# Attention and mixture-of-experts layer on one core: value matmuls issued in two places of a step instead of four

**Profiler page.** How to read it: one execution, slowest core, us unless ns; L and a number is a source line. 1 busy time by engine, 2 the same in 40 slices (tenths; PEclk the granted TensorE clock), 3 DMA queues, 4 the chain that set the end, 5 groups by cost and what they waited for, 6 DMA issues and landing times.

```text
span 828.9 us, 20452 instructions
## 1 busy us (share of the span) xinstructions
PE 724.8 (87%) x6316; PEld 476.9 (58%) x6316; DVE 603.0 (73%) x1556; ACT 477.8 (58%) x933; POOL 354.1 (43%) x584
## 2 busy tenths in 40 slices
PE   3899999999999999999999999998889869979900
PEld 2466656566666666666666656664557546657700
DVE  3887878888888878888788888886497995332141
ACT  2476667776676776777766777666536414543300
POOL 3144334443344443444433444335214367754534
PEclk9999999999999999999999999999989989999955
DMA  3303311111111111111111111110102105334420
GB/s 99 111 14 112 99 37 33 32 38 53 36 32 32 32 54 41 32 32 32 51 44 32 32 32 44 51 26 13 39 28 88 39 26 146 118 94 137 122 72 30
DMA packets 67666, 45.87 MB, mean 55 GB/s; under 512 B 8264, under 2 KB 60026, under 8 KB 67632
## 3 DMA queue, kind: packets, MB, share of 16 engines
q1 hardware_dynamic: 65584, 41.65, 18.1%
q0 software_dynamic: 2048, 3.80, 1.4%
HBM read 22.87 MB, written 14.31 MB: 45 GB/s over the span
## 4 chain that ended last, share of the span: by engine, by line
PE 48%; DVE 29%; issue 13%; POOL 5%; DMA 2%; ACT 1%; SPq 1%; DVEq 1%; POOLq 0%; ACTq 0%
PE bank L622 8%; DVE part_max L1163 7%; PE bank L637 6%; PE bank L662 5%; PE bank L677 5%; PE bank L640 3%; PE bank L900 2%; PE bank L649 2%; PE bank L886 2%; PE bank L599 2%; PE bank L726 2%; PE bank L600 2%; PE bank L681 2%; DVE row_max L1163 2%; DVE rot L1097 2%
## 5 line engine op out<-in xcount | busy, mean ns | idle before, releaser
L1526 POOL TENSOR_SCALAR_AFFINE_SELECT probs<-probs 128x256 f32<-128x256 f32 (+1 forms) x384 | 188.3, 491 | 331.3 <-ACT probs L934 324.9
L934 ACT ACTIVATE probs<-bank 128x512 f32<-128x512 f32 x384 | 226.0, 599 | 81.9 <-PE bank L662 76.0
L1163 DVE TENSOR_REDUCE part_max<-bank 128x4 f32<-128x512 f32 x256 | 175.8, 687 | 54.7 <-PE bank L637 31.5
L637 PE MATMUL bank<-KM,QS 128*128 128x512 bf16 x384 | 147.5, 384 | 13.1 <-DVE part_max L1163 9.3
L662 PE MATMUL bank<-QS,KM 128*128 128x256 bf16 (+1 forms) x1024 | 141.8, 246 | 2.6 <-ACT probs L934 1.8
L662 PEld LDWEIGHTS bank<-QS,KM 128*128 128x128 bf16 x1024 | 86.1, 98 | 65.8 <-ACT probs L934 4.3
L1163 DVE TENSOR_REDUCE row_max<-bank 128x4 f32<-128x512 f32 x128 | 87.5, 683 | 20.4 <-PE bank L640 20.4
L640 PE MATMUL bank<-mask_neg,ident_bf 128*128 128x512 bf16 x256 | 97.3, 380 | 0.0
L677 PE MATMUL bank<-probs,V 128*32 128x256 f32 x1024 | 81.8, 391 | 0.0
L622 PE MATMUL bank<-parts,sel 128*128 128x256 bf16 x384 | 71.0, 276 | 0.0
L816 PE MATMUL bank<-fw,KM 128*128 128x128 f32 x512 | 63.6, 284 | 4.7 <-DVE resid L1318 3.2
(11 more groups left out here) (185 smaller groups left out, 1178.0 us busy)
## 6 DMA issues: line engine op xcount, KB each, us to landing
KM<-KS SPq DMA_DIRECT2D x128, 64.0 KB, 2.0
x_in<-in_L_attn_x SPq DMA_DIRECT2D x32, 128.0 KB, 2.2
x_res<-in_L_attn_x SPq DMA_DIRECT2D x32, 128.0 KB, 2.3
x_rows<-x SPq DMA_DIRECT2D x32, 128.0 KB, 1.9
x_in<-x_rows SPq DMA_DIRECT2D x16, 256.0 KB, 3.0
out<-y_out SPq DMA_DIRECT2D x16, 256.0 KB, 2.4
w<-in_L_ffn_W SPq DMA_DIRECT2D x16, 256.0 KB, 3.0
slot_inputs<-empty_slots SPq DMA_DIRECT2D x4, 322.5 KB, 2.8
```

The costliest lines, as they stand in the source:

```text
L637: mm = pe.matmul(max_ring[i % 2][:, :], QS[m.par][:, j, qb * P:(qb + 1) * P], KM[m.par][:, :, j, kb * P:(kb + 1) * P], start=True, stop=(q ...
L934: act.activation(probs[:, i, :], score_ps[i % 2][:, :], ACT.Exp, scale=SCALE).then_inc(p_sb, 1)
L1163: dve.tensor_reduce(to, max_ring[i % 2][:, :].rearrange("p (g k) -> p g k", k=P), AX.X, ALU.max).then_inc(max_rd, 1)
L1526: pool.affine_select(out=diag, in_=diag, pattern=[[0, heads], [1, P]], compare_op=ALU.is_ge, fill=0.0, base=0, channel_multiplier=-1).then ...
```

**Starting point.**

| | before |
|---|---|
| measured, median of 3 | 833.84 us |
| profiled execution, span | 828.9 us |
| PE / PE weight load | 724.8 us (87%) / 476.9 us (58%) |
| DVE | 603.0 us (73%) |
| ACT | 477.8 us (58%) |
| GpSimd (POOL) | 354.1 us (43%) |
| chain that ended last | PE 48%, DVE 29%, issue 13%, POOL 5% |
| 200 to 400 us: PE, DVE, ACT busy | 194.4, 167.6, 140.0 us of 200 |
| granted PE clock, 200 to 400 us | 1.00 |

**Computes.**

```python
x = _layernorm(x + attn(x)); x = _layernorm(x + moe_ffn(x))

def attn(x):                      # 16 heads of 8, causal
    Q, K, V = proj(Wq, bq), proj(Wk, bk), proj(Wv, bv)
    Q, K = _apply_rope(Q, cos, sin), _apply_rope(K, cos, sin)
    scores = einsum('bhqd,bhkd->bhqk', Q, K) / sqrt(8)
    scores = where(causal, scores, -1e10)
    att = softmax(scores, axis=-1)
    y = einsum('bhqk,bhkd->bhqd', att, V)      # the matmuls that the change moves
    return einsum('bth,oh->bto', y.reshape(B, T, H), Wo) + bo
```

**Change tried.** PE issues `value(0)` directly before `value(1)`, after score group 8, instead of after score group 5; and `value(2)` directly before `value(3)`, after the last maximum group, instead of after maximum group 9. All matmuls, semaphores and the programs of the other engines stay as they are.

```diff
                 maximum(3)
                 score(5)
-                value(0)
                 maximum(4)
                 score(6)
                 maximum(5)
                 score(7)
                 maximum(6)
                 score(8)
+                value(0)
                 value(1)
                 maximum(7)
                 score(9, 10)
@@
                 keys(1)
                 maximum(9)
-                value(2)
                 queries(0)
                 maximum(10)
                 if w is not None:
                     route(w)
                 queries(1)
                 maximum(11)
+                value(2)
                 value(3)
```

**After the run.** The kernel now needs 1.6% more time.

The changed kernel takes 845.16 us (median of 4 runs, 844.22 to 846.71) against 832.65 us for the kernel before on the same chips (831.04 to 833.98): 1.0165 times as long, 95% interval 1.0137 to 1.0193. 847 us was forecast, 837 to 854 us as the range.

The account below looks back on a forecast made before the run. Attention steps were taken as bounded alternately by DVE and by PE alone. A loss of 0.55 less 0.1, 0.45 us a step in some 30 of 32 sequences, added 13.5 us to 833.8: about 847 us, range 837 to 854 (8 in 10).

Parts of the forecast that it names:

- Head tile 0 comes out of a stretch where DVE sets the pace, and goes into PE's own.: Attention stage: moving tile 0's value matmuls adds 0.79 us to PE's stretch; where it left, PE only waits longer for DVE.
- Head tile 2 comes out of the same stretch: PE's own stretch: removing tile 2 takes off 0.79 us, cancelling tile 0's addition, with perhaps 0.1 us saved at the joins.
- Behind the last maximum PE has 0.17 us to spare: Before the shift matmuls: tile 2 fills 0.17 us idle and moves them 0.62 us back, less if two tiles cost under 1.58 us.
- The value bias add moves back by 0.7 us: On DVE, the add waits for the value projection, 0.7 us later, query shifts behind it; DVE's busy stretch starts 0.5-0.6 us later.
- The sum.: Whole step: 0.55 us less 0.1 us for the joins, 0.45 us a step in some 30 of 32 sequences, 13.5 us.
- The way to the other side: Step end: earlier last maximum makes later shift matmuls free, joins save 0.2 us a step, 828 us; over 0.3% faster: 0.10.

**Why the direction and the size came out as forecast, and which terms did not.**

The main cause: a step of this pipeline has a stretch in which PE waits for DVE and a stretch in which everything waits for PE, and the change puts one head tile's value matmuls into the second and moves another one behind the last maximum, where the next step's start waits for it. The first move costs 0.49 us a step and the second gives back 0.14 us; a step went from 17.42 to 17.78 us. With head tile 0 moved alone the kernel took 845.4 us, 1.5% more than before; with head tile 2 moved alone it took 828.56 us, 0.47% less. So the loss comes from head tile 0. In the steady steps the two add up to 0.35 us of the change's 0.36, and 0.36 us over 32 sequences is 11.5 us of the 12.5 us measured. In the times of whole kernels +12.1 and -4.7 us make only 7.4 us. A part of that gap is in two early steps of the changed kernel's trace, where PE waits 1.28 and 1.92 us for DMA and before 1.38 us once; the rest is open.

Point by point:

- **Head tile 0 comes out of a stretch where DVE sets the pace, and goes into PE's own.** Right. In the changed kernel PE waits 0.64 us for DVE before maximum group 5 and 0.36 us before maximum group 6, where in the kernel before it waited 0.28 us, before maximum group 6 alone; so nothing is won where the tile left. With tile 0 moved alone, the stretch from maximum group 6, where PE's own part of a step begins, to the last maximum took 7.61 us instead of 7.13, and the rest of the step stayed within 0.01 us.
- **Head tile 2 comes out of the same stretch, so tiles 0 and 2 cancel there, but for 0.1 us saved at the joins, where a group of value matmuls meets the groups beside it.** Right in kind, +0.48 and -0.79 us when moved alone, but the saving was too small: with both, the stretch got 0.29 us shorter. Tiles 0 and 1 in a row take PE 1.44 us instead of 2 x 0.79, 0.14 us less for the one join. And a small wait went that was not seen: in the kernel before, the weight load of the first key placement (the matmuls that bring the next sequence's keys into their layout) waits for a copy on ACT, and with tile 0 ahead of it that copy is done. The row of before:

```profile
305.68 0.10 PEld L622 LDWEIGHTS bank<-k_parts,sel 128*128 128x128 bf16 x1 [0.27 <-ACT parts L952]
```

  From the maximum matmul ahead of it, PE needed 0.82 us to that placement (304.86 to 305.68); in the changed kernel it is 0.66 us (313.54 to 314.20). That is 0.16 us a step.
- **Behind the last maximum PE has 0.17 us to spare, so the shift matmuls, which wait for DVE's result from the row maxima, move back by 0.79 - 0.17 = 0.62 us, less a join.** This is the term that was mis-sized. They moved by 0.31 us. The pair cost 0.65 us more than one tile (1.44 against 0.79), and the room was 0.34 us, not 0.17: from the value projection's start to the shift matmuls it took 0.89 us before (311.53 to 312.42), with the wait for DVE in it, and takes 0.55 us now (302.17 to 302.72). 0.17 us was PE's idle time in the matmul row. The weight load's row of the same place has twice that:

```profile
312.41 0.45 PEld L649 LDWEIGHTS bank<-ident_bf,shift 128*128 128x128 bf16 x8 [0.36 <-DVE shift L1175]
```

  In the matmul row the value projection's 0.71 us reach past the next matmul's start (302.17 + 0.71 = 302.88 us against 302.72 us in the changed kernel), so this row hides a part of a wait, and here the weight load's idle time was the one to take: 0.36 us, for 0.34 us of room. It can also be too much: before the first key placement it was 0.27 us, and the placement came 0.16 us earlier. The Trainium skill ("Perfetto Trace Analysis", Identifying the Most-Contended Engine) says that the matmul busy share is not a good measure of how close PE is to its limit, because pipelined matmuls look smaller in the trace, and advises the busy share of weight loads beside the use of its arithmetic. Taken over from shares of a window to a single wait, that points the same way as the 0.36 us here.
- **The value bias add moves back by 0.7 us, the query shifts with it, and DVE's busy stretch starts 0.5 to 0.6 us later.** Nearly right. Against the last maximum's mask matmul the add starts 0.64 us later (2.60 us behind it, 1.96 us before), and from the shift matmuls to maximum group 6 of the next step it takes 0.34 us more, on top of the 0.31 us ahead of them: 0.65 us. Part of the path was another than the forecast named. The transposes of x share a bank with the projected values and wait until DVE has read them: PE's matmul rows put 0.7 us on this wait over the whole run before, and 6.4 us after. With the values projected into a different bank, this wait went and 0.18 of the 0.34 us came back; the kernel took 839.88 us, 0.9% above before instead of 1.65%. The other 0.16 us is put down to DVE's own order: the query shifts follow the add, and in that run's trace they start 0.20 us later behind the shift matmuls than before, and so does score group 0, which needs them. That is read from the trace; no run took it away. The kernel's wait goes by the bank and not by the columns, of which the two use different halves. The Trainium skill ("PSUM — Partial Sum Buffer", PSUM bank collisions raise a hardware error) says to guard PSUM by bank and group of 32 partitions, or simply by bank, and not by address; no run here shows what an unguarded access does.
- **The sum.** 0.45 us a step was forecast (0.55 less 0.1) and 0.36 us came: 0.65 us at the end and start of the step, less 0.29 us before it. Both terms were larger than forecast, and their errors, +0.10 and -0.19 us, cancelled in part. Within the 0.65 us, too, the shift matmuls moved half as far as forecast and the rest came behind them. That 847 us lay so close to 845.16 us is in part luck; that it was slower, by a per cent or two, is not.
- **The way to the other side: the earlier last maximum pays for the later shift matmuls, and the joins save 0.2 us: 828 us.** It did not hold for the change. Something like it is what the second move does alone, at 828.56 us, but through the 0.79 us that leave PE's stretch, and with the shift matmuls still 0.31 us later.

One theory fell on the way. Issuing the value projection ahead of the last head tile was expected to bring the bias add forward and give back 9 us. The kernel took 846.0 and 846.7 us in two executions (two others took 1,201 and 1,802 us, for a reason that is open), because the add also waits for that last head tile: V has two buffers, and the tile reads the one that the add is to write. The row of that run has "[0.73 <-PE bank L681]" where the changed kernel has "[0.67 <-PE bank L606]".

**What to carry to other kernels.**

Before work that doesn't depend on its place is moved on an in-order engine, mark on the chain of waits where another engine sets the pace and where this one does: the same 0.79 us of matmuls cost nothing that the runs show in one stretch and 0.49 us a step in the other. Judge the halves of a reordering apart: here one half changed the time by -0.5% and the other by +1.5%. Read PE's slack from the idle time of the weight load as well as that of the matmul (here the room was 0.34 us, with 0.17 us in one row and 0.36 us in the other), and before a producer is issued earlier, list all that its consumer waits for, the reader of the buffer it overwrites too.

**What the runs showed of the hardware.**

Two head tiles of f32 value matmuls in a row (32 matmuls with 32-column weights) take 1.44 us from the first's start to the next group's, where each alone takes 0.79 us up to the next group's start: 0.14 us less with the two in a row, at a granted clock of 1.00. What the 0.14 us is was not tried.

With a matmul group waiting for DVE, its weight load's row showed 0.36 us idle and the matmul's row 0.17 us, and 0.34 us of other matmuls fitted in. With a group waiting for ACT, the weight load's row showed 0.27 us and the matmul's none, and the group came 0.16 us earlier once the wait was gone.
